# The last three down steps of a fused attention and FFN kernel, token tile by token tile

## The chip, the cores and the metric

One Trainium2 chip, eight cores. Each core computes one sequence of the batch (512 tokens of 512 channels) with all weights, and the cores exchange nothing. The metric is the device time of the slowest core in microseconds, as the median of its runs.

## The reference

Per sequence `x` (512 tokens by 512 channels) and one row `c`; `mod` gives six rows of 512 (`sa, ca, ga, sb, cb, gb`).

```python
mod = (silu(c) @ wmod).reshape(6, 512)
ga, gb = clamp_away_from_zero(ga), clamp_away_from_zero(gb)   # sign kept, magnitude at least 0.25
h = layernorm(x) * (1 + ca) + sa
x = x + ga * attn(h)          # k, v, r = h @ W.T; decayed sums over time; sigmoid(r) * num / den; @ Wo.T
h = layernorm(x) * (1 + cb) + sb
gate, up = split(h @ ternary(w_gate_up).T)                    # 2048 each
hid = silu(gate) * up
hn = hid * rsqrt(mean(hid * hid over the 2048) + 2**-23)      # one factor per token
x = x + gb * (hn @ ternary(w_proj).T)
```

`ternary` replaces each group of 64 weights by -s, 0 or s, where s is the mean magnitude of the group.

## The kernel before, in words

The kernel is written with hand-set orders: each engine has its own instruction stream, and semaphores join them. Four 128-token tiles `t` = 0 to 3 make up the sequence, and the 2048 hidden channels are 16 blocks of 128, `j` = 0 to 15 (`NJ` = 16).

In the FFN part TensorE (PE) goes through the loop over `j`. Two up tiles (`up_tile(2j)` is the gate, `up_tile(2j+1)` the up half; 8 matmuls each, the weights in two float32 parts against h2) fill banks 4 to 6. ScalarE (ACT) takes silu of the first into `sg`, VectorE (DVE) multiplies with the second into `hid` (line 1254). Then the block is split into a high and a low part: `split_hid` on ACT (line 874) writes the high one, `split_hid_lo` on DVE (line 1227) the low one. A down step of block j needs both: `wait_down(j)` waits for `lo_ready`, and `down_tile(j, t)` is 2 matmuls of 128x512 into `bank[t]`, for four token tiles 8 matmuls (line 582). The loop runs the down step of block j - 2 behind the up tiles of block j, so that steps 14 and 15 come behind the loop. A down step releases its slot of `hid_s` (`RING_HID` slots) and of the projection weights.

Besides this, `square` on ACT (line 887) writes the squares of each hid block, and they have to be summed over all blocks. Blocks 0 and 1 start two running sums, `ssq` (even blocks) and `wv` (odd blocks). Blocks 2 to `LAST_BY_DMA` = 11 are added by transfers that GpSimd (POOL) issues with an addition at the destination (`add_squares`, line 1348). Such a transfer waits until the one before it into the same sum has landed: its `wait_ge(sq_added[j % 2], ...)`. On DVE, `join_sums` (line 1234) adds `wv` to `ssq`, and `join_square` (line 1240) adds the squares of blocks 12 to 15 one by one. PE then sums over the 128 partitions (`sum_tokens`, line 594), DVE scales (`ms`, line 1293), POOL takes the power -1/2 (`inv`, line 1359), and each output tile is multiplied by `inv` and by the row of gates (`scale_out`, line 1285) and added to the residual `xs` (`add_residual`, line 1290, or POOL at line 1362). SyncE (SP) stores each tile.

Weights are quantized along the way on ACT and DVE, and a transfer from POOL (`widen`, line 1326) puts the finished bf16 values into float32 places, `wq_gu` or `wq_proj`. POOL's queue carries both the widening transfers and those of the squares, in the order of its program. The last widened blocks are the projection block of steps 12 and 13 and the up block of j = 15; the projection block of steps 14 and 15 is written by DVE itself (line 1019).

## Time and profile before

| | us |
|---|---|
| median of 2 runs (210.36 to 210.72) | 210.54 |
| profiled execution, whole time | 210.13 |
| its span on the slowest core (core 5) | 208.3 |
| spans of its cores | 192.7 to 208.3 |
| PE busy on core 5, share of the span | 190.3, 91% |
| DVE busy on core 5, share of the span | 174.7, 84% |
| ACT busy on core 5, share of the span | 133.5, 64% |

The span runs from the first to the last instruction of a core; the time of the execution is 1.8 us more. Stretches of the span are given in us from its start, on core 5 unless another core is named.

### The profile page before, as it was taken

The page shows a single profiled execution, that of the slowest core. Times are in us where ns is not written, and L with a number is a line of the kernel's source. Part 1 is how long each engine was busy: PE and PEld are TensorE (multiplying, and loading weights), DVE is VectorE, ACT ScalarE, POOL GpSimd, SP SyncE. Part 2 cuts the span into 40 slices and gives each one's busy share as a digit, 9 for nine tenths or more (in the row PEclk, how much of TensorE's full clock was granted, in tenths as well). Part 3 has the DMA queues.
Part 4 walks back from the last instruction along what each step waited for, and adds up shares of the span by engine and source line. Part 5 has one row for each costly group of instructions (what it writes and reads, how often), then busy time and mean ns, then how long its engine had stood idle before and what let it go on. Part 6 is the DMA issues. An engine that isn't in the chain of part 4 may idle for free.

```text
span 208.3 us, 2422 instructions; the slowest of 8 cores (192.7 to 208.3 us)
## 1 busy us (share of the span) xinstructions
PE 190.3 (91%) x752; PEld 135.8 (65%) x752; DVE 174.7 (84%) x265; ACT 133.5 (64%) x208; POOL 43.4 (21%) x50
## 2 busy tenths in 40 slices
PE   1997999999999957899699999999999999999970
PEld 0882478877844415667466777777778777888850
DVE  2687899998689399999999999799888697897753
ACT  3438715885562447989998898788879697223400
POOL 1200060617040020110220412141221053030051
PEclk9999988888888885688888888888888888889997
DMA  6899999950339930036977699794808095544005
GB/s 118 248 313 350 312 337 313 302 210 22 102 108 267 302 128 0 0 101 204 300 243 265 148 305 305 177 339 140 252 9 245 0 264 149 143 163 92 0 0 201
DMA packets 13646, 38.96 MB, mean 187 GB/s; under 512 B 1601, under 2 KB 1601, under 8 KB 13506
## 3 DMA queue, kind: packets, MB, share of 16 engines
q1 hardware_dynamic: 9170, 25.18, 39.3%
q0 software_dynamic: 4464, 13.63, 22.6%
q8 instruction: 6, 0.10, 0.2%
q14 instruction: 6, 0.05, 0.1%
HBM read 24.12 MB, written 1.05 MB: 121 GB/s over the span
## 4 chain that ended last, share of the span: by engine, by line
PE 73%; DVE 10%; DMA 5%; ACT 5%; SPq 3%; issue 2%; POOL 1%; DVEq 0%; ACTq 0%
PE bank L558 26%; PE bank L582 14%; PE bank L527 14%; PE bank L533 7%; PE bank L476 6%; DMA wmod_sb<-in_wmod_t 5%; PE bank L495 4%; DVE wmod_sb L963 2%; DVE xn L1285 1%; DVE ln_st L945 1%; ACT q_abs L712 1%; DVE wq_gu L1019 1%; ACT q_scale L734 1%; PE bank L483 1%; DVE q_abs L1007 1%
## 5 line engine op out<-in xcount | busy, mean ns | idle before, releaser
L558 PE MATMUL bank<-h,wq_gu 128*128 128x512 f32 x240 | 68.9, 443 | 0.0
L558 PEld LDWEIGHTS bank<-h,wq_gu 128*128 128x128 f32 x240 | 51.5, 216 | 9.5
L734 ACT ACTIVATE q_scale<-bank 128x512 bf16<-128x512 f32 x48 | 28.7, 598 | 22.0 <-PE bank L476 22.0
L582 PE MATMUL bank<-wq_proj,hid_s 128*128 128x512 f32 x128 | 40.2, 458 | 0.0
L582 PEld LDWEIGHTS bank<-wq_proj,hid_s 128*128 128x128 f32 x128 | 27.1, 213 | 4.5
L476 PE MATMUL bank<-q_abs,group_mean 128*128 128x512 bf16 x48 | 21.6, 450 | 2.4 <-ACT q_scale L734 2.4
L527 PE MATMUL bank<-h,kvr_hi 128*128 128x512 f32 x72 | 22.2, 451 | 0.0
L1326 POOL DMA_DIRECT2D wq_gu<-q_abs x14 | 8.8, 635 | 51.4 <-DVE q_abs L1012 51.4
L527 PEld LDWEIGHTS bank<-h,kvr_hi 128*128 128x128 f32 x72 | 15.7, 220 | 3.5 <-issue 0.3
L963 DVE CUSTOM_DVE_ANT_0 wmod_sb<-wmod_sb,c_silu 128x512 f32<-128x512 f32 x24 | 16.3, 696 | 1.5 <-DMA wmod_sb<-in_wmod_t 1.5
L903 ACT ACTIVATE sg<-bank 128x512 f32<-128x512 f32 x16 | 9.6, 600 | 12.3 <-PE bank L558 11.8
L533 PE MATMUL bank<-wo_raw,rw 128*128 128x512 f32 x32 | 17.3, 699 | 0.0
L476 PEld LDWEIGHTS bank<-q_abs,group_mean 128*128 128x128 bf16 x48 | 5.1, 106 | 17.0 <-issue 14.2
L1254 DVE TENSOR_TENSOR hid<-bank,sg 128x512 f32<-128x512 f32 x16 | 11.0, 688 | 5.5 <-PE bank L558 5.4
L1007 DVE TENSOR_TENSOR q_abs<-q_abs,q_mask 128x2048 bf16<-128x2048 bf16 (+1 forms) x14 | 15.0, 1069 | 0.6
L993 DVE TENSOR_TENSOR q_scale<-q_scale,q_abs 128x2048 bf16<-128x2048 bf16 (+1 forms) x14 | 14.9, 1068 | 0.2
L997 DVE TENSOR_TENSOR q_mask<-q_scale,q_abs 128x2048 bf16<-128x2048 bf16 (+1 forms) x14 | 14.9, 1066 | 0.1
L1001 DVE TENSOR_TENSOR q_abs<-q_abs,q_scale 128x2048 bf16<-128x2048 bf16 (+1 forms) x14 | 14.9, 1066 | 0.0
L712 ACT ACTIVATE q_abs<-raw 128x1024 bf16<-128x1024 f32 x14 | 14.7, 1053 | 0.0
L874 ACT ACTIVATE hid_s<-hid 128x512 fp32r<-128x512 f32 x16 | 10.1, 632 | 5.9 <-DVE hid L1254 5.9
L1109 DVE RECIPROCAL den<-den 128x512 f32<-128x512 f32 x4 | 13.4, 3338 | 0.0
L533 PEld LDWEIGHTS bank<-wo_raw,rw 128*128 128x128 f32 x32 | 7.1, 222 | 8.9 <-issue 8.7
(102 smaller groups left out, 289.0 us busy)
## 6 DMA issues: line engine op xcount, KB each, us to landing
raw<-in_blocks SPq DMA_DIRECT2D x14, 512.0 KB, 4.5
wq_gu<-q_abs POOLq DMA_DIRECT2D x14, 512.0 KB, 3.7
wmod_sb<-in_wmod_t SPq DMA_DIRECT2D x12, 512.0 KB, 10.5
raw_more<-in_blocks SPq DMA_DIRECT2D x10, 512.0 KB, 5.2
wq_proj<-q_abs POOLq DMA_DIRECT2D x7, 512.0 KB, 3.7
kvr_raw<-in_w_kvr SPq DMA_DIRECT2D x2, 768.0 KB, 15.1
ssq<-hid_sq POOLq DMA_DIRECT2D x5, 256.0 KB, 4.3
wv<-hid_sq POOLq DMA_DIRECT2D x5, 256.0 KB, 5.9
```

The source lines that it names most:

```text
L476: nc.tensor.matmul(bank[MEAN_BANK][:], group_mean[:], abs_block(q)[:, piece * PIECE:(piece + 1) * PIECE], start=True, stop=True).then_inc( ...
L527: mm = nc.tensor.matmul(into[:], (kvr_hi, kvr_lo)[wp][:, c, w, k, :], h[:, hp, k, :], start=first_one, stop=last_one)
L533: mm = nc.tensor.matmul(bank[Y_BANKS[t]][:], rw[:, c, t * P:(t + 1) * P], wo_raw[:, c, :], start=c == 0, stop=c == KD - 1)
L558: mm = nc.tensor.matmul(bank[UP_BANKS[n % 3]][:], wq_gu[:, gu_place(j), k, g, :], h2[:, part, k, :], start=(part == 0 and k == 0), stop=(p ...
L582: mm = nc.tensor.matmul(bank[t][:], hid_s[:, j % RING_HID, part, t * P:(t + 1) * P], wq_proj[:, j // 2 % RING_PROJ, j % 2, :], start=(j == ...
L712: nc.scalar.activation(abs_block(q), raw_block(q), ACT.Abs).then_inc(abs_ready, 1)
L734: nc.scalar.activation(q_scale[:, (q + 1) % RING_SCALE, piece * PIECE:(piece + 1) * PIECE], bank[MEAN_BANK][:], ACT.Copy).then_inc(mean_re ...
L963: nc.vector.tensor_tensor_reduce(w, w, c_silu[:], 1.0, start, ALU.mult, ALU.add, mod[:, n:n + 1]).then_inc(mod_done, 1)
L993: nc.vector.tensor_tensor(scale_unit(n), scale_unit(n), abs_unit(n), ALU.subtract).then_inc(rest_ready, 1)
L997: nc.vector.tensor_tensor(mask_unit(n), scale_unit(n), abs_unit(n), ALU.is_lt).then_inc(mask_ready, 1)
L1001: nc.vector.tensor_tensor(abs_unit(n), abs_unit(n), scale_unit(n), ALU.add).then_inc(value_ready, 1)
L1007: nc.vector.tensor_tensor(abs_unit(n), abs_unit(n), mask_unit(n), ALU.mult).then_inc(masked, 1)
```

## The change

The down steps of blocks 12, 13, 14 and 15 leave the loop (`DOWN_LATE` = 12). Behind the last up tile PE runs step 12 whole, and then for each token tile the matmuls of steps 13, 14 and 15 together, so that the bank of tile 0 is finished first. The sum over the squares (`sum_tokens`) stands behind tile 0 (`SUM_TILE`). `hid_s` has four slots in place of three; to make room the two rows of gates share one tile, `gate_rows`.

The squares of blocks 12 and 13 go by transfers too (`LAST_BY_DMA` = 13). DVE keeps two squares to add (14 and 15) and `join_sums`, which moves behind the product of block 15. The last two DVE instructions of the last projection block move behind the product of block 14.

At the end DVE makes all output tiles: tile 0 is multiplied by the gates ahead of `inv`, then scaled and added in one instruction; tiles 1 to 3 are each scaled, added, and stored alone. POOL adds none, and SP's four stores wait for one semaphore in the order of the tiles.

```diff
-RING_HID = 3
+RING_HID = 4
-LAST_BY_DMA = NJ - 5
+LAST_BY_DMA = NJ - 3
+DOWN_LATE = NJ - 4
+SUM_TILE = 0
...
-            sp.wait_ge(pool_out_ready, 1)
-            sp.dma_start(out_v[0], xs[:, 0]).then_inc(out_out, 16)
-            for n, t in enumerate(VECTOR_OUT):
-                sp.wait_ge(vector_out_ready, n + 1)
+            for t in range(TT):
+                sp.wait_ge(out_ready, t + 1)
                 sp.dma_start(out_v[t], xs[:, t]).then_inc(out_out, 16)
-                if n == 0:
-                    sp.wait_ge(pool_out_ready, 2)
-                    sp.dma_start(out_v[1], xs[:, 1]).then_inc(out_out, 16)
...
-                if j >= 2:
+                if 2 <= j < DOWN_LATE + 2:
                     wait_down(j - 2)
...
+            wait_down(DOWN_LATE)
+            for t in range(TT):
+                mm = down_tile(DOWN_LATE, t)
+            mm.then_inc(down_done, 1)
             wait_down(NJ - 2)
             for t in range(TT):
-                if t == SUM_BESIDE:
+                down_tile(NJ - 3, t)
+                down_tile(NJ - 2, t)
+                if t == 0:
+                    wait_down(NJ - 1)
+                down_tile(NJ - 1, t).then_inc(out_filled, 1)
+                if t == SUM_TILE:
                     pe.wait_ge(bcast_read, 2)
                     pe.wait_ge(sq_joined, NJ - LAST_BY_DMA)
                     sum_tokens(ssq[:]).then_inc(ssq_filled, 1)
-                down_tile(NJ - 2, t)
-            wait_down(NJ - 1)
-            for t in range(TT):
-                down_tile(NJ - 1, t).then_inc(out_filled, 1)
...
+            def join_square(j):
+                dve.wait_ge(sq_ready, j + 1)
+                if j == NJ - 2:
+                    dve.wait_ge(sq_added[j % 2], LAST_BY_DMA // 2 * 16)
+                else:
+                    dve.wait_ge(sq_joined, 2)
+                nc.vector.tensor_tensor(ssq[:], ssq[:], hid_sq[:, j % RING_SQ, :], ALU.add).then_inc(sq_joined, 1)
             def join_sums():
-                for i in range(2):
-                    dve.wait_ge(sq_added[i], (LAST_BY_DMA - i) // 2 * 16)
+                dve.wait_ge(sq_joined, 1)
+                dve.wait_ge(sq_added[1], (LAST_BY_DMA - 1) // 2 * 16)
                 nc.vector.tensor_tensor(ssq[:], ssq[:], wv[:], ALU.add).then_inc(sq_joined, 1)
...
                 if j == NJ - 1:
-                    join_square(LAST_BY_DMA + 2)
+                    join_square(NJ - 2)
...
+                if j == NJ - 2:
                     mask(LAST_UNIT)
                     signed_in_place(LAST_UNIT)
-                if j == NJ - 2:
-                    join_sums()
-                    join_square(LAST_BY_DMA + 1)
...
-            join_square(NJ - 2)
+            join_sums()
             split_hid_lo(NJ - 1)
             join_square(NJ - 1)
...
+            dve.wait_ge(out_filled, 1)
+            nc.vector.tensor_tensor(xn2[:, 0, :], bank[0][:], gate_rows[:], ALU.mult).then_inc(out_scaled, 1)
             dve.wait_ge(ssq_filled, 1)
             nc.vector.tensor_scalar(ms[:], bank[MEAN_BANK][:, 0:TT], 1.0 / HID, RMS_EPS,
                                     ALU.mult, ALU.add).then_inc(ms_ready, 1)
             dve.wait_ge(inv_ready, 1)
-            scale_out(0)
+            nc.vector.scalar_tensor_tensor(out=xs[:, 0], in0=xn2[:, 0, :], scalar=inv[:, 0:1], in1=xs[:, 0],
+                                           op0=ALU.mult, op1=ALU.add).then_inc(out_ready, 1)
             scale_out(1)
+            add_residual(1)
             scale_out(2)
+            add_residual(2)
             scale_out(3)
-            add_residual(2)
             add_residual(3)
```

The instruction order of PE from the up tiles of block 14 on, before. `wq_gu` marks the matmuls of up tiles, `wq_proj` those of down steps, `ones,ssq` the sum over the squares:

```order
L558 MATMUL bank<-h,wq_gu 128x512 x16
L582 MATMUL bank<-wq_proj,hid_s 128x512 x8
L558 MATMUL bank<-h,wq_gu 128x512 x16
L582 MATMUL bank<-wq_proj,hid_s 128x512 x14
L594 MATMUL bank<-ones,ssq 128x1 x4
L582 MATMUL bank<-wq_proj,hid_s 128x512 x10
```

The same place of PE in the change, from the down step of block 11 on:

```order
L574 MATMUL bank<-wq_proj,hid_s 128x512 x8
L550 MATMUL bank<-h,wq_gu 128x512 x32
L574 MATMUL bank<-wq_proj,hid_s 128x512 x14
L586 MATMUL bank<-ones,ssq 128x1 x4
L574 MATMUL bank<-wq_proj,hid_s 128x512 x18
```

The 8 matmuls of step 12 no longer stand between the up tiles of blocks 14 and 15; behind the last up tile 14 matmuls come ahead of the sum as before, and 18 in place of 10 behind it.

DVE from the last projection block on, before, with what each waits for in brackets (`hid<-bank` is the product of a block, `hid_s<-hid,hid_s` the low part, `ssq<-` the joins):

```order
L1007 TENSOR_TENSOR q_abs<-q_abs,q_mask 128x1024 [waits value_ready,mask_ready]
L1019 TENSOR_TENSOR wq_proj<-q_abs,q_sign_first 128x1024 [waits masked,sign_ready,down_done,kvr_filled]
L1227 TENSOR_TENSOR hid_s<-hid,hid_s 128x512 [waits hi_ready]
L1254 TENSOR_TENSOR hid<-bank6,sg 128x512 [waits lo_ready,sq_ready,silu_ready,up_filled]
L1234 TENSOR_TENSOR ssq<-ssq,wv 128x512 [waits sq_added1,sq_added0]
L1240 TENSOR_TENSOR ssq<-ssq,hid_sq 128x512 [waits sq_joined,sq_ready]
L1227 TENSOR_TENSOR hid_s<-hid,hid_s 128x512 [waits hi_ready]
L1240 TENSOR_TENSOR ssq<-ssq,hid_sq 128x512 [waits sq_joined,sq_ready]
L1254 TENSOR_TENSOR hid<-bank5,sg 128x512 [waits lo_ready,sq_ready,silu_ready,up_filled]
L1240 TENSOR_TENSOR ssq<-ssq,hid_sq 128x512 [waits sq_joined,sq_ready]
L1227 TENSOR_TENSOR hid_s<-hid,hid_s 128x512 [waits hi_ready]
L1240 TENSOR_TENSOR ssq<-ssq,hid_sq 128x512 [waits sq_joined,sq_ready]
```

The same place of DVE in the change:

```order
L1227 TENSOR_TENSOR hid_s<-hid,hid_s 128x512 [waits hi_ready]
L1257 TENSOR_TENSOR hid<-bank6,sg 128x512 [waits lo_ready,sq_ready,silu_ready,up_filled]
L1007 TENSOR_TENSOR q_abs<-q_abs,q_mask 128x1024 [waits value_ready,mask_ready]
L1019 TENSOR_TENSOR wq_proj<-q_abs,q_sign_first 128x1024 [waits masked,sign_ready,down_done,kvr_filled]
L1227 TENSOR_TENSOR hid_s<-hid,hid_s 128x512 [waits hi_ready]
L1237 TENSOR_TENSOR ssq<-ssq,hid_sq 128x512 [waits sq_added0,sq_ready]
L1257 TENSOR_TENSOR hid<-bank5,sg 128x512 [waits lo_ready,sq_ready,silu_ready,up_filled]
L1243 TENSOR_TENSOR ssq<-ssq,wv 128x512 [waits sq_added1,sq_joined]
L1227 TENSOR_TENSOR hid_s<-hid,hid_s 128x512 [waits hi_ready]
L1237 TENSOR_TENSOR ssq<-ssq,hid_sq 128x512 [waits sq_joined,sq_ready]
```

The joining of the two sums (`ssq<-ssq,wv`) now stands between the product of block 15 and its low part.

The end of POOL's queue in the change. Before it is the same without the last two transfers (`ssq<-hid_sq` and `wv<-hid_sq`) and with two additions of output tiles at the end:

```order
L1332 DMA wq_proj<-q_abs 128x1024 [waits signed_ready,down_done,kvr_filled]
L1332 DMA wq_gu<-q_abs 128x1024 [waits signed_ready,up_filled]
L1354 DMA wv<-hid_sq 128x512 [waits sq_added1,sq_ready]
L1354 DMA ssq<-hid_sq 128x512 [waits sq_added0,sq_ready]
L1354 DMA wv<-hid_sq 128x512 [waits sq_added1,sq_ready]
L1365 TENSOR_TENSOR inv<-ms,minus_half 128x4 [waits ms_ready]
```

The first `wv` transfer is that of block 11, the last that of block 13, and it waits for the landing of the first.

## Rows read from the trace of the kernel before

**Rows 1.** All cores: span and mean granted clock, three of eight cores.

```profile
core 1: 196.2 us, clock 0.954
...
core 4: 208.1 us, clock 0.833
core 5: 208.3 us, clock 0.838
```

**Rows 2.** Core 5, last stretch: length, busy PE, PEld, DVE, ACT, POOL, clock, DMA.

```profile
188.00:200.00 12.00, 12.00 (x59) 10.06 (x58) 7.83 (x12) 4.03 (x7) 0.49 (x1) 1.00 0.13 24
```

**Rows 3.** Core 5, the chain that ended last: start, duration, what.

```profile
189.82 1.81 PE bank L582 x8
191.64 3.63 PE bank L558 x16
195.26 3.18 PE bank L582 x14
```

**Rows 4.** Core 5, timeline of blocks 13 and 14 on DVE: start, duration, idle before.

```profile
187.08 0.69 DVE L1007 TENSOR_TENSOR q_abs<-q_abs,q_mask 128x1024 bf16<-128x1024 bf16 x1
187.98 1.22 DVE L1019 TENSOR_TENSOR wq_proj<-q_abs,q_sign_first 128x1024 fp32r<-128x1024 bf16 x1 [0.20 <-DVE q_abs L1007]
189.12 0.68 DVE L1227 TENSOR_TENSOR hid_s<-hid,hid_s 128x512 fp32r<-128x512 f32 x1
189.86 0.69 DVE L1254 TENSOR_TENSOR hid<-bank,sg 128x512 f32<-128x512 f32 x1
...
191.46 0.69 DVE L1234 TENSOR_TENSOR ssq<-ssq,wv 128x512 f32<-128x512 f32 x1 [0.90 <-DMA wv<-hid_sq]
```

**Rows 5.** Core 5, timeline of block 15 on DVE, ACT and PE.

```profile
194.88 3.13 PEld L582 LDWEIGHTS bank<-wq_proj,hid_s 128*128 128x128 f32 x14
...
195.30 0.69 DVE L1254 TENSOR_TENSOR hid<-bank,sg 128x512 f32<-128x512 f32 x1 [1.15 <-PE bank L558]
...
196.03 0.63 ACT L874 ACTIVATE hid_s<-hid 128x512 fp32r<-128x512 f32 x1 [1.42 <-DVE hid L1254]
...
196.69 0.69 DVE L1227 TENSOR_TENSOR hid_s<-hid,hid_s 128x512 fp32r<-128x512 f32 x1
197.30 0.69 DVE L1240 TENSOR_TENSOR ssq<-ssq,hid_sq 128x512 f32<-128x512 f32 x1
198.10 1.04 PEld L594 LDWEIGHTS bank<-ones,ssq 128*128 128x128 f32 x8
```

**Rows 6.** Core 5, timeline of the output tiles.

```profile
199.06 2.15 PEld L582 LDWEIGHTS bank<-wq_proj,hid_s 128*128 128x128 f32 x10
199.09 2.56 PE L582 MATMUL bank<-wq_proj,hid_s 128*128 128x512 f32 x10
...
200.65 2.73 DVE L1285 SCALAR_TENSOR_TENSOR xn<-bank,inv,gb_rows 128x512 f32<-128x512 f32 x4 [1.22 <-POOL inv L1359]
201.48 2.49 POOL L1362 TENSOR_TENSOR xs<-xn,xs 128x512 f32<-128x512 f32 x2 [0.94 <-DVE xn L1285]
202.78 0.35 SPq L455 DMA_DIRECT2D out<-xs  x1
203.29 1.83 DVE L1290 TENSOR_TENSOR xs<-xn,xs 128x512 f32<-128x512 f32 x2
...
205.41 0.45 SPq L458 DMA_DIRECT2D out<-xs  x1
```

**Rows 7.** Core 5, POOL's last transfers: start, duration of the issue.

```profile
184.96 0.55 POOL L1326 DMA_DIRECT2D wq_gu<-q_abs  x1
185.48 0.92 POOL L1348 DMA_DIRECT2D wv<-hid_sq  x1
```

**Rows 8.** Issue to landing, core 5: last two widening transfers, then the last `wv`.

```profile
DMA to landing us min/median/max: 2.9/4.1/5.3
DMA to landing us min/median/max: 5.9/5.9/5.9
```

**Rows 9.** The same for core 4's last `wv`.

```profile
DMA to landing us min/median/max: 4.3/4.3/4.3
```

More of the change, by code:

```diff
@@ L177, in attn_ffn_block @@
         c_silu = keep("c_silu", [P, D], F32)
-        ga_rows = keep("ga_rows", [P, D], F32)
+        gate_rows = keep("gate_rows", [P, D], F32)
         ident = keep("ident", [P, P], F32)
@@ L281, in attn_ffn_block @@
         out_scaled = sem("out_scaled")
-        vector_out_ready = sem("vector_out_ready")
-        pool_out_ready = sem("pool_out_ready")
+        out_ready = sem("out_ready")
         def gu_place(j):
@@ L743, in take_gate @@
                 act.wait_ge(bcast_filled, n + 1)
+                if n > 0:
+                    act.wait_ge(wo_scaled, KD)
                 nc.scalar.activation(rows[:], bank[into][:], ACT.Copy).then_inc(bcast_read, 1)
@@ L819, in _ @@
             take_mean(0, 1)
-            take_gate(0, ga_rows, BCAST_BANK)
+            take_gate(0, gate_rows, BCAST_BANK)
             abs_and_sign(1)
@@ L907, in _ @@
                 if j == GATE_BESIDE:
-                    take_gate(1, gb_rows, MEAN_BANK)
+                    take_gate(1, gate_rows, MEAN_BANK)
                 for q, piece in pieces[0:1] if j > 1 else ():
@@ L1228, in split_hid_lo, with join_sums @@
                                         hid_s[:, j % RING_HID, 0, :].bitcast(F32), ALU.subtract).then_inc(lo_ready, 1)
-            def join_sums():
-                for i in range(2):
-                    dve.wait_ge(sq_added[i], (LAST_BY_DMA - i) // 2 * 16)
-                nc.vector.tensor_tensor(ssq[:], ssq[:], wv[:], ALU.add).then_inc(sq_joined, 1)
             def join_square(j):
                 dve.wait_ge(sq_ready, j + 1)
-                dve.wait_ge(sq_joined, j - LAST_BY_DMA)
+                if j == NJ - 2:
+                    dve.wait_ge(sq_added[j % 2], LAST_BY_DMA // 2 * 16)
+                else:
+                    dve.wait_ge(sq_joined, 2)
                 nc.vector.tensor_tensor(ssq[:], ssq[:], hid_sq[:, j % RING_SQ, :], ALU.add).then_inc(sq_joined, 1)
+            def join_sums():
+                dve.wait_ge(sq_joined, 1)
+                dve.wait_ge(sq_added[1], (LAST_BY_DMA - 1) // 2 * 16)
+                nc.vector.tensor_tensor(ssq[:], ssq[:], wv[:], ALU.add).then_inc(sq_joined, 1)
             for j in range(NJ):
@@ L1284, in scale_out @@
                 dve.wait_ge(out_filled, t + 1)
-                nc.vector.scalar_tensor_tensor(out=xn2[:, t, :], in0=bank[t][:], scalar=inv[:, t:t + 1], in1=gb_rows[:],
+                nc.vector.scalar_tensor_tensor(out=xn2[:, t, :], in0=bank[t][:], scalar=inv[:, t:t + 1], in1=gate_rows[:],
                                                op0=ALU.mult, op1=ALU.mult).then_inc(out_scaled, 1)
@@ L1289, in add_residual @@
                 dve.wait_ge(out_scaled, t + 1)
-                nc.vector.tensor_tensor(xs[:, t], xn2[:, t, :], xs[:, t], ALU.add).then_inc(vector_out_ready, 1)
+                nc.vector.tensor_tensor(xs[:, t], xn2[:, t, :], xs[:, t], ALU.add).then_inc(out_ready, 1)
+            dve.wait_ge(bcast_read, 2)
+            dve.wait_ge(out_filled, 1)
+            nc.vector.tensor_tensor(xn2[:, 0, :], bank[0][:], gate_rows[:], ALU.mult).then_inc(out_scaled, 1)
             dve.wait_ge(ssq_filled, 1)
@@ L1339, in _ @@
                 pool.wait_ge(prod_done, 3 + k // 3)
-                nc.gpsimd.tensor_tensor(wo_raw[:, k, :], wo_raw[:, k, :], ga_rows[:], ALU.mult).then_inc(wo_scaled, 1)
+                nc.gpsimd.tensor_tensor(wo_raw[:, k, :], wo_raw[:, k, :], gate_rows[:], ALU.mult).then_inc(wo_scaled, 1)
             root(2, TT, TT + 2)
@@ L1359, in _ @@
             nc.gpsimd.tensor_tensor(inv[:], ms[:], minus_half[:], ALU.pow).then_inc(inv_ready, 1)
-            for t in POOL_OUT:
-                pool.wait_ge(out_scaled, t + 1)
-                nc.gpsimd.tensor_tensor(xs[:, t], xn2[:, t, :], xs[:, t], ALU.add).then_inc(pool_out_ready, 1)
 def kernel(L0_attn_x, L0_attn_Wk, L0_attn_Wv, L0_attn_Wr, L0_attn_Wo, L0_attn_time_decay, L0_attn_time_first,
```

6 lines of the change are left out of this document (1 added, 5 removed).

## The prediction

> **What bounds the kernel now.** First the spans of the cores [rows 1]: core 5 ends last, at 208.3 us, with core 4 beside it at 208.1, and both have a mean granted clock of 0.83 to 0.84 against 0.954 on core 1, which is done at 196.2. The change neither adds nor removes a matmul, so I leave these 12 us where they are and work on core 5. Near its end the clock is back: from 188 to 200 us it is 1.00, the level of 2.4 GHz, and PE is busy 12.00 of 12.00 us [rows 2]. So until the sum over the squares PE has no hole to close.
>
> Next the chain that ended last [rows 3]. It is PE from up tile to down step to up tile, until the up tiles of block 15 end at 195.26. Behind that the timeline tells more than the chain [rows 5]. The product of block 15 starts at 195.30, the high part at 196.03, the low part at 196.69, the last square is added at 197.30 and done at 197.99, and PE's weight load for the sum starts at 198.10. PE had 14 matmuls for this time, whose loads run to 194.88 + 3.13 = 198.01. Both ways reach 198.10 within 0.1 us. Then comes a stretch in which PE is not the limit [rows 6]: the four scalings start at 200.65, though the loads of PE's last matmuls end at 201.21 and the matmuls at 201.65. Four scalings by DVE, two additions by POOL, two by DVE; the last addition ends at 203.29 + 1.83 = 205.12, and the last store is issued at 205.41. From there to the end of the span are 2.9 us of storing. The whole tail is 198.10 to 205.41 plus storing, and this is where the change acts.
>
> **The down step of block 12 moves.** PE does the same matmuls in another order. The up tiles of block 15 come 1.81 us sooner [rows 3] and end at 193.45. Before, the down step gave cover to three things, which are now exposed.
>
> First, the weights of these up tiles. The widening transfer starts at 184.96 [rows 7]; the slower of the last two took 5.3 us [rows 8], which is 190.26, and PE now wants them where the down step of block 12 began: 189.82 by the chain [rows 3], and its loads run 0.38 ahead (194.88 to 195.26 [rows 3, 5]), so at 189.44. That would be 0.8 us of waiting in front of the up tiles. I come back to what it costs.
>
> Second, DVE. The product of block 14 stays at 189.86, since it waits for PE. Behind it come 0.61 us (the spacing of independent additions, 196.69 to 197.30 [rows 5]), the masking, 0.90 to the signs, 1.14 to the low part of block 14 [rows 4], and 0.61 each for this low part and for the square of block 14. So the product of block 15 starts at 189.86 + 0.61 + 0.90 + 1.14 + 0.61 + 0.61 = 193.73, not at 193.49. DVE costs 0.24 of the 1.81 us. The high part follows 0.73 later, the low part 0.66 after that [rows 5]: 194.46 and 195.12, if nothing stands in the way.
>
> Third, the two squares that go to transfers. This removes one addition of DVE (0.69) and makes room, but not on the path. What it adds is a wait in front of the low part: the joining of the sums now stands between product and low part, and wants the transfer of block 13 at 193.73 + 0.61 = 194.34. That transfer goes into the same sum as that of block 11, and POOL issues it only when that one has landed. Block 11's is issued at 185.48 [rows 7] and took 5.9 us [rows 8]: it lands at 191.4, as DVE's wait of 0.90 us up to 191.46 shows too [rows 4]. So block 13's starts at 191.4, however soon its squares are ready.
>
> How long it takes alone no row shows. The first of the two widening transfers, with nothing ahead of it, took 2.9 us, of which the issue is 0.55 as for the other: 2.35 from the end of the issue [rows 7, 8]. With 0.92 for the issue of squares that is 0.92 + 2.35 = 3.3 us. The bounds are 2.9 (the fastest row) and 5.9 (the slowest of these). I take 3.3, because the queue is empty but for block 12's squares; it lands at 194.7.
>
> The Trainium skill (DMA: Bandwidth & Descriptors, section "Anatomy of one DMA") says that a transfer issued by GpSimd has a fixed cost of about 2.0 us besides its bytes at 436 GB/s, most of it for the confirmation of the landing. By it, as an estimate, 256 KB take 2.6 us behind the issue and 3.5 us with it, so that the transfer would land at 194.9, 0.2 us later than in my sum; the forecast would be 209.6 in place of 209.5. It speaks against putting such a transfer close in front of a wait.
>
> So the joining starts at 194.75, the low part at 195.36, and the last square is added from 195.97 to 196.66. **PE behind the last up tile.** Its loads go on at 194.88 - 1.81 = 193.07. After 12 matmuls at 0.224 (3.13 by 14 [rows 5]) it stands at 195.75 and waits for the low part of block 15, until 196.1. Two matmuls more, 196.6; then the sum waits for the last square, and starts 0.11 after its end, as before: 196.77. That is 1.33 us sooner than 198.10. Of the 1.81 us, 0.24 went to DVE's queue and 0.24 to the transfer.
>
> **The end.** From the sum's load to the first scaling are 200.65 - 198.10 = 2.55 us, through `ms` and POOL's power, and nothing in this changes: `inv` serves at 199.32. Tile 0 was multiplied by the gates ahead of it, at about 197.1, under PE's sum, so this costs nothing; without that cover it would be 0.7. Then DVE has seven instructions in a row: tile 0, and scale and add for tiles 1 to 3. A scaling takes 0.68 (2.73 by 4 [rows 6]). An instruction that needs the result of the one just before starts later than an independent one: 0.90 in place of 0.61 with the masking, where 0.20 were idle [rows 4]. For the three additions I take 0.8 behind their scaling, and 0.61 from an addition to the next scaling. So the last addition starts at 199.32 + 0.68 + 0.8 + 0.61 + 0.8 + 0.61 + 0.8 = 203.62 and ends at 204.31. PE has 18 matmuls behind the sum: its loads end at 196.77 + 0.96 + 18 x 0.215 (2.15 by 10 [rows 6]) = 201.6, and the last tile is filled 0.44 later, at 202.04. The last scaling wants it at 202.82, so PE is late for nothing, by a margin of 0.8 us.
>
> POOL's two additions end at 201.48 + 2.49 = 203.97, and DVE's two took 1.83 us beside them in place of 1.3 [rows 6]. This 0.5 us goes away. The Trainium skill (SBUF — State Buffer, section "Who interferes with whom") says that a DVE instruction with two inputs in SBUF and a GpSimd one that reads SBUF exclude each other; the rows agree (1.83 against 1.3). By that rule DVE's seven instructions run free in the change, and the sum above holds.
>
> **The stores.** The last one was issued 0.29 us after its addition, because three stood close together; one alone follows in 0.06 (POOL's first tile, done at 201.48 + 2.49 by 2 = 202.72, issued at 202.78). In the change they are 1.4 us apart, so the last issue is at 204.4 against 205.41. That is 1.0 us less, and storing is as long as before. The rest has one answer: the wider `hid_s` and the shared row of gates move addresses only, and the wait for `wo_scaled` is for work of the attention part, done long before.
>
> The sum is 1.81 - 0.24 - 0.24 = 1.33 to the sum over the squares, and -0.3 behind it (4.99 us from `inv` to the end of the last addition against 4.47 before, less 0.2 at the store): 1.0 us. On the profiled execution 210.13 - 1.0 = 209.1; the median of the runs is 0.4 above it, so I say **209.5 us**. That is 0.5% less, and within 2%, about what a measurement of this kernel can tell from no change.
>
> **Rivals.** *No wait for the transfer.* On core 4 block 11's transfer took 4.3 us in place of 5.9 [rows 9]. Then block 13's lands over a microsecond sooner, and DVE never waits. The low part is 0.24 sooner, so the gain is 1.25 in place of 1.0; with 0.7 in place of 0.8 for each of the three dependent additions it is 1.55. That gives 209.0 to 209.3. For it speaks core 4; against it that the slower of the two cores counts. Chance 0.25.
>
> *The transfer of block 13 takes the place of the wait that was removed.* It decides from a landing at 195.7 on: every microsecond behind 194.3 delays joining, low part, the last down steps and the sum, one for one. With 4.3 us it lands at 195.7, the low part starts at 196.4, and the gain is zero: 210.5. With 5.9 us it lands at 197.3 and the low part starts at 197.95, 2.6 us later than in my sum: 212.1, slower than before by 1.6 us. The same queue gave 5.9 to a transfer of this size on this core, with others ahead of it. Chance 0.2 for about 210.5, 0.08 for 211 and more.
>
> *The weights of block 15 come late.* If they land at 190.26, the up tiles end at 194.3 and the product of block 15 starts then, 0.6 later than in my sum. Joining starts at 194.95 and everything behind it is 0.2 later: 209.7. This lies in the range of the forecast.
>
> *PE becomes the bound.* If the matmuls of the tail ran at 0.81 of the clock, each would take 0.26 in place of 0.215: 18 of them 0.8 us more, which the margin of 0.8 just takes, and 12 ahead of it 0.5. That gives 209.8 to 210.3. Against it is the 1.00 from 188 us on. Chance 0.07.
>
> *The clock of cores 4 and 5 itself.* If the other order, or anything else, had these cores granted the clock of core 1, up to 12 us would go: about 198. Nothing in the change aims at it; the cause of the low clock can't be read from these rows. Chance 0.05.
>
> **How the numbers follow.** The forecast, 209.5 with its own spread of 0.3, has a chance of 0.35. Range: from 208.5 (no wait, short additions, the lower end of the runs) to 211.2 (transfer late by a microsecond and a half). Outside are the latest landings and the clock. Faster by over 2% is under 206.3, only the clock gives that: 0.05. Slower by over 2% is over 214.8, two late transfers in a row: 0.02. Within 2%: 0.93.
>
> **What would show it.** In the profile after: the up tiles of block 15 end 1.8 us sooner counted from the up tiles of block 14; DVE's joining of the sums directly behind the product of block 15, with a short wait for the transfer into `wv`; PE's first hole in the last 20 us, 0.3 us long, ahead of the third step of tile 0; the sum over the squares 1.3 us sooner; seven DVE instructions in 5 us behind `inv`; four stores 1.4 us apart. I am wrong if POOL's last transfer lands later than 1.4 us behind the product of block 15, if it is issued before block 11's has landed, or if the last addition waits for PE.

## The result and the profile after

| | before | after |
|---|---|---|
| median of the runs, us | 210.76 (12 runs, 210.27 to 211.26) | 209.13 (14 runs, 208.58 to 210.17) |
| ratio of after to before, 95% interval | | 0.9934 (0.9911 to 0.9958) |
| profiled execution, us | 210.13 | 208.68 |
| its span on the slowest core, core 5 both times | 208.3 | 206.9 |

By the ratio 1.4 us are gone (0.9 to 1.9), by the medians 1.6, against 1.0 in the forecast. The experiments below ran where the cores had a mean clock of 0.94 and more, so that the kernel before takes about 196 us there in place of 210.8, and their ratios and ranges leave out the few slow runs, those with the low clock on a die or over 1.5% above the fastest of their kernel. Each is compared with runs of the kernel before on the same chip.

The cores of the profile after, two of eight, answer to [rows 1]. The mean clock of core 5 is what it was.

```profile
core 4: 205.8 us, clock 0.841
core 5: 206.9 us, clock 0.838
```

The timeline of core 5 after, from the up tiles of block 14 on (start, duration, what, idle time ahead and what ended it), answers to [rows 4 to 7]:

```profile
186.36 0.91 POOL L1354 DMA_DIRECT2D wv<-hid_sq  x1
186.44 7.22 PEld L550 LDWEIGHTS bank<-h,wq_gu 128*128 128x128 f32 x32
186.66 7.42 PE L550 MATMUL bank<-h,wq_gu 128*128 128x512 f32 x32
...
191.24 0.85 POOL L1354 DMA_DIRECT2D wv<-hid_sq  x1 [3.08 <-DMA wv<-hid_sq]
...
194.33 0.69 DVE L1257 TENSOR_TENSOR hid<-bank,sg 128x512 f32<-128x512 f32 x1
194.93 0.69 DVE L1243 TENSOR_TENSOR ssq<-ssq,wv 128x512 f32<-128x512 f32 x1
195.05 0.63 ACT L874 ACTIVATE hid_s<-hid 128x512 fp32r<-128x512 f32 x1 [1.62 <-DVE hid L1257]
...
195.72 0.69 DVE L1227 TENSOR_TENSOR hid_s<-hid,hid_s 128x512 fp32r<-128x512 f32 x1
196.32 0.68 DVE L1237 TENSOR_TENSOR ssq<-ssq,hid_sq 128x512 f32<-128x512 f32 x1
196.53 0.31 PEld L574 LDWEIGHTS bank<-wq_proj,hid_s 128*128 128x128 f32 x2 [0.15 <-issue]
197.12 0.97 PEld L586 LDWEIGHTS bank<-ones,ssq 128*128 128x128 f32 x8 [0.29 <-issue]
...
198.04 4.33 PE L574 MATMUL bank<-wq_proj,hid_s 128*128 128x512 f32 x18
...
199.53 0.75 DVE L1301 SCALAR_TENSOR_TENSOR xs<-xn,inv,xs 128x512 f32<-128x512 f32 x1 [1.15 <-POOL inv L1365]
200.20 0.75 DVE L1286 SCALAR_TENSOR_TENSOR xn<-bank,inv,gate_rows 128x512 f32<-128x512 f32 x1
200.31 4.49 SPq L453 DMA_DIRECT2D out<-xs  x4
200.98 0.69 DVE L1291 TENSOR_TENSOR xs<-xn,xs 128x512 f32<-128x512 f32 x1
...
203.75 0.69 DVE L1291 TENSOR_TENSOR xs<-xn,xs 128x512 f32<-128x512 f32 x1
```

The joining of the sums (line 1243) starts 0.60 behind the product of block 15, without a wait. PE's holes ahead of the third step of tile 0 and of the sum are 0.15 and 0.29 us. The 32 up matmuls run through.

The two executions differ before the late steps begin: the weight loads of the up tiles of block 14 start at 186.44, and before they started about 0.8 us sooner. This is no steady loss, as on core 4 they start at 185.13 before and at 185.12 after. So I count from there (A), to the load for the sum over the squares (B), to the first scaling by `inv` (C), to the end of the last addition (E), to the end of the span. For the kernel before, A is this row of core 5:

```profile
185.62 3.78 PEld L558 LDWEIGHTS bank<-h,wq_gu 128*128 128x128 f32 x16
```

| us | A to B | B to C | C to E | E to end | A to end |
|---|---|---|---|---|---|
| before, core 5 (from [rows 5, 6]) | 12.48 | 2.55 | 4.47 | 3.18 | 22.68 |
| after, core 5 | 10.68 | 2.41 | 4.91 | 2.46 | 20.46 |

On this core the end is 2.2 us shorter: 1.8 by the sum being sooner, -0.4 by DVE's seven instructions, 0.7 by the stores, and 0.1 behind the sum. The 0.8 us that this core lost earlier take the span back to 1.4.

The middle of this execution ran at the low clock on cores 4 to 7 alone. Cores 0 to 3 had means of 0.96 and more, and there both waits of the prediction occur. On core 0 PE's loads wait 0.53 us for the weights of block 15 (0.52 to 0.57 on the four cores), and the joining waits 0.51 us for the transfer (0.40 to 0.51):

```profile
171.36 3.59 PEld L550 LDWEIGHTS bank<-h,wq_gu 128*128 128x128 f32 x16
171.80 0.54 POOL L1332 DMA_DIRECT2D wq_gu<-q_abs  x1
...
175.48 3.52 PEld L550 LDWEIGHTS bank<-h,wq_gu 128*128 128x128 f32 x16 [0.53 <-DMA wq_gu<-q_abs]
...
180.66 0.69 DVE L1243 TENSOR_TENSOR ssq<-ssq,wv 128x512 f32<-128x512 f32 x1 [0.51 <-DMA wv<-hid_sq]
```

The transfer of these weights is issued 0.44 us behind A on cores 0 to 3 and 0.6 to 0.7 us ahead of A on cores 4 to 7 (on core 5 at 185.83). At the low clock PE comes to this place late, and POOL's queue is ahead of it.

### The profile page after: what moved, and what is told of

It is laid out like the page before. It is cut to its first block, busy times and chain, and to the rows that moved or that the text cites. A ratio compares the mean times of both kernels' runs of the same rounds, so it can differ in the third digit from the quotient of the medians.

```text
span 206.9 us, 2422 instructions; the slowest of 8 cores (191.0 to 206.9 us)
## 1 busy us (share of the span) xinstructions
PE 191.4 (92%) x752; PEld 137.3 (66%) x752; DVE 174.1 (84%) x265; ACT 133.3 (64%) x208; POOL 42.6 (21%) x50
## 4 chain that ended last, share of the span: by engine, by line
PE 66%; DVE 9%; ACT 7%; DMA 7%; issue 7%; SPq 2%; POOL 1%; POOLq 1%; ACTq 0%; DVEq 0%
PE bank L550 22%; PE bank L519 14%; PE bank L574 11%; PE bank L525 7%; PE bank L468 6%; DMA wmod_sb<-in_wmod_t 5%; PE bank L487 4%; DMA wv<-hid_sq 2%; DVE wmod_sb L963 1%; DVE ln_st L945 1%; ACT q_abs L709 1%; ACT hf L758 1%; ACT q_scale L731 1%; PE bank L475 1%; DVE xs L1291 1%
## 5 line engine op out<-in xcount | busy, mean ns | idle before, releaser
L731 ACT ACTIVATE q_scale<-bank 128x512 bf16<-128x512 f32 x48 | 28.7, 598 | 21.6 <-PE bank L468 21.5
L468 PE MATMUL bank<-q_abs,group_mean 128*128 128x512 bf16 x48 | 21.6, 450 | 2.4 <-ACT q_scale L731 2.4
L519 PE MATMUL bank<-h,kvr_hi 128*128 128x512 f32 x72 | 22.2, 451 | 0.0
```

The costliest lines, as they stand in the source:

```text
L468: nc.tensor.matmul(bank[MEAN_BANK][:], group_mean[:], abs_block(q)[:, piece * PIECE:(piece + 1) * PIECE], start=True, stop=True).then_inc( ...
L519: mm = nc.tensor.matmul(into[:], (kvr_hi, kvr_lo)[wp][:, c, w, k, :], h[:, hp, k, :], start=first_one, stop=last_one)
L731: nc.scalar.activation(q_scale[:, (q + 1) % RING_SCALE, piece * PIECE:(piece + 1) * PIECE], bank[MEAN_BANK][:], ACT.Copy).then_inc(mean_re ...
```

## The experiments

Every kernel ran on all 8 cores; "in the tail" means from A to the end on the slowest core of its profile. The table gives the ratio to the kernel before on the same chip with its 95% interval, and the difference in us that it makes of 196. Runs e1 to e4 shared one chip, e0, e5, e8 and e9 another, e6 and e10 to e12 a third, so a difference between two rows is one of two ratios.

| kernel | ratio | interval | us | A to B | B to C | C to E | E to end |
|---|---|---|---|---|---|---|---|
| the change again (e0) | 0.9909 | 0.9864 to 0.9954 | -1.8 | 12.50 | 2.40 | 4.92 | 2.40 |
| output part alone (e1) | 0.9986 | 0.9942 to 1.0029 | -0.3 | 13.56 | 3.08 | 4.91 | 2.48 |
| change with old output part (e2) | 0.996 | 0.9922 to 0.9998 | -0.8 | 11.18 | 2.48 | 4.79 | 3.38 |
| low part first (e3) | 0.9924 | 0.9883 to 0.9964 | -1.5 | 11.67 | 2.40 | 4.92 | 2.40 |
| transfer held back (e4) | 1.0166 | 1.0105 to 1.0227 | +3.3 | 15.42 | 3.47 | 6.34 | 2.45 |
| squares 12, 13 by DVE (e5) | 1.0018 | 0.9986 to 1.005 | +0.4 | 12.27 | 2.41 | 4.91 | 2.45 |
| sum behind tile 1 (e6) | 1.0022 | 0.9987 to 1.0058 | +0.4 | 12.35 | 2.53 | 4.91 | 2.45 |
| step 12 in the loop (e8) | 1.0017 | 0.998 to 1.0054 | +0.3 | 12.29 | 2.41 | 5.99 | 2.43 |
| POOL's queue in new order (e9) | 0.9871 | 0.9835 to 0.9906 | -2.5 | 10.68 | 2.41 | 4.91 | 2.42 |
| e8 with its hole filled (e10) | 0.9987 | 0.9947 to 1.0026 | -0.3 | 12.28 | 2.41 | 4.92 | 2.41 |
| before, squares of 11 first (e11) | 1.0006 | 0.9976 to 1.0037 | +0.1 | 13.66 | 2.55 | 4.47 | 3.28 |
| weights first only (e12) | 0.9934 | 0.9896 to 0.9972 | -1.3 | 11.21 | 2.41 | 4.91 | 2.52 |

A profile is one execution, and A to B holds the waits for weights that it happened to have, so the ratios decide and the tail says where to look. Most cores of each profile had neither a late landing nor the low clock in the tail, and on these A to the end agrees closely: 22.5 to 22.9 us in the kernel before (its cores at the full clock), 22.7 to 22.9 in e1, 21.6 to 21.9 in e2, 20.9 to 21.1 in the change (e0), 21.4 to 21.6 in e3, 22.0 to 22.2 in e5, e8 and e10, 22.2 to 22.3 in e6, 20.9 to 21.0 in e12 and 20.4 to 20.7 in e9. I call these the ordinary cores.

**Which part of the change gains?** e1 puts the output part into the kernel before, e2 takes it out of the change.

```diff
 # e1, on the kernel before
+            dve.wait_ge(out_filled, 1)
+            nc.vector.tensor_tensor(xn2[:, 0, :], bank[0][:], gb_rows[:], ALU.mult).then_inc(out_scaled, 1)
             dve.wait_ge(inv_ready, 1)
 # ... then tile 0 scaled and added, scale_out(t) and add_residual(t) for t = 1, 2, 3; POOL adds none,
 # ... and SP's four stores wait for one semaphore in the order of the tiles
```

> The kernel before with only the output part of the change: DVE multiplies tile 0 by the gates ahead of inv, then seven instructions in a row, POOL adds no tile, each tile stored alone. PE's order and the squares are as before. Theory A (the output part gains only because the change has bank 0 filled early): here DVE has to make all eight passes over tiles behind the sum, against six before with two more on POOL, so the last addition ends about 0.5 us later than before and the store gives back 0.25: 0.2 to 0.7 us slower than the kernel before. Rival B (the output part is a gain of its own, through POOL's additions no longer holding DVE's and the spaced stores): 0.3 to 0.8 us faster than the kernel before.

> The change with the output part of the kernel before: four scalings by DVE, two additions by POOL, two by DVE, stores as before. PE's late down steps and the squares by transfers stay. Theory A: the sum over the squares comes 1.8 us sooner as in the change, but the last scaling waits for PE's last tile (filled 2.8 us behind the first scaling in the change), then come two additions and the close stores, so that the gain against the kernel before is 0.6 to 1.2 us, less than the 1.4 of the change. Rival B (the output part carries the gain): equal to the kernel before within 0.3 us. Rival C (the output part gives nothing): 1.4 us faster than the kernel before, as the change.

e1 came out between the two theories, at the kernel before within its interval (-1.1 to +0.6 us). Its profile shows why: bank 0 is filled late there, and DVE waits for it.

```profile
185.79 0.69 DVE L1292 TENSOR_TENSOR xn<-bank,gb_rows 128x512 f32<-128x512 f32 x1 [0.94 <-PE bank L577]
186.61 0.75 DVE L1295 SCALAR_TENSOR_TENSOR xs<-xn,inv,xs 128x512 f32<-128x512 f32 x1
```

From B to E it needs 7.99 us against 7.02 before, and the stores give 0.7 back: 0.3 us slower in the tail. e2 kept 0.8 us, as theory A had it, and the wait that was forecast for the last scaling is there:

```profile
189.77 0.75 DVE L1292 SCALAR_TENSOR_TENSOR xn<-bank,inv,gate_rows 128x512 f32<-128x512 f32 x1 [0.61 <-PE bank L580]
190.44 1.28 DVE L1297 TENSOR_TENSOR xs<-xn,xs 128x512 f32<-128x512 f32 x2
```

By the ratios the order of PE and the output part are each worth less alone (0.8 and 0.3 us) than together (1.8), but the intervals overlap. The ordinary cores say the same more sharply: about 0.9 us and nothing alone, 1.6 together.

**Is the late step 12 what brings the sum forward?** e8 leaves it in the loop, e10 fills the hole that this opens, and e5 gives the squares of blocks 12 and 13 back to DVE.

```diff
 # e8
-DOWN_LATE = NJ - 4
+DOWN_LATE = NJ - 3
-            wait_down(DOWN_LATE)
 # ... the whole step behind the loop goes
 # e10, besides
                 if t == 0:
+                    pe.wait_ge(hid_ready, NJ - 1)
+                    hold_clock(12, HOLD_BANKS[0])
                     wait_down(NJ - 1)
 # e5, with the joins in the order that its expectation gives
-LAST_BY_DMA = NJ - 3
+LAST_BY_DMA = NJ - 5
```

> The change with the down step of block 12 left between the up tiles of blocks 14 and 15, the last three steps by token tiles as in the change. PE then has 4 matmuls (0.9 us) behind the last up tile before it needs the low part of block 15, which takes 2.1 us, and the sum over the squares needs the last square 0.7 us after that. Theory A (step 12 behind the up tiles is what brings the sum forward): the sum comes about 3.0 us behind the last up tile, 1.8 us later than in the change, with a hole of 1.2 us and one of 0.5 us in PE: 1.3 to 2.0 us slower than the change. Rival B (the late step brings nothing, since the weights and the transfer are waited for instead): within 0.4 us of the change.

> The variant with step 12 left in the loop, in whose profile PE has a hole of 1.4 us ahead of the third step of tile 0 and then runs 18 matmuls in 5.95 us in place of 4.35, at a granted clock of 0.50 to 0.65; here 12 matmuls of 128x128 that nobody reads fill the hole. Theory A (of the 1.8 us that this variant loses against the change, the hole itself moves the sum by little and the clock costs the rest): PE's last 18 matmuls take 4.4 us again, and the kernel is 0.8 to 1.6 us faster than with the open hole, so about 0.8 to 1.5 us faster than the kernel before. Rival B (the hole is the loss, the clock changes nothing for the end): as with the open hole, so equal to the kernel before within 0.4 us.

> The change with the squares of blocks 12 and 13 added by DVE as before: the two sums and block 12 are joined ahead of the product of block 15, block 13 between product and low part (in the time of the high part), and blocks 14 and 15 one after the other behind the low part. POOL issues no transfer for blocks 12 and 13. Theory A (the last square of block 14 costs one more addition behind the low part): the sum over the squares comes 0.6 us later than in the change: 0.3 to 0.8 us slower than the change. Rival B (the transfer of block 13 is late often enough that DVE's additions are the better way): the same as the change or up to 0.5 us faster.

e8 lost 2.1 us against the change: theory A, a little above its range. A to B is 12.29 us on all 8 cores, the same as in the kernel before at the full clock; that is 1.1 us more than on the ordinary cores of the change (11.2) and 1.6 more than in a tail without any wait for weights (e9's 10.68). So without the late step 12 the sum comes no sooner than before. And e8 has something that no theory of the change had. The rows of e8, core 4, and then the window behind its hole (length, busy PE, PEld, DVE, ACT, POOL, clock, DMA):

```profile
182.07 0.30 PEld L574 LDWEIGHTS bank<-wq_proj,hid_s 128*128 128x128 f32 x2 [1.75 <-issue]
...
183.58 5.95 PE L574 MATMUL bank<-wq_proj,hid_s 128*128 128x512 f32 x18
...
188.21 0.75 DVE L1282 SCALAR_TENSOR_TENSOR xn<-bank,inv,gate_rows 128x512 f32<-128x512 f32 x1 [0.99 <-PE bank L574]
```

```profile
184.00:188.00 4.00, 4.00 (x12) 3.09 (x11) 2.11 (x3) 0.00 (x0) 1.03 (x1) 0.57 0.17 66
```

Behind a hole of 1.4 us (1.75 in the loads) the granted clock was 0.57 from 184 to 188, which is the lower of the two levels (1.2 GHz) for most of it, and the 18 matmuls took 5.95 us in place of 4.35. DVE then waits 0.99 us for a tile. This was so on 3 of the 8 cores. In e10, where 12 small matmuls fill 0.84 us of the hole and leave 0.7, all 8 cores take 4.4 us for the 18 matmuls:

```profile
182.98 0.84 PE L593 MATMUL bank<-group_mean 128*128 128x128 bf16 x12
...
185.98 4.35 PE L574 MATMUL bank<-wq_proj,hid_s 128*128 128x512 f32 x18
```

In the time it gained 0.6 us against e8, with intervals that overlap, where 0.8 to 1.6 were expected; at 0.3 us faster than the kernel before it fits rival B as well. Each is one profile, and 5 of e8's 8 cores kept the clock with the hole open, so that the filling kept it on the other 3 is likely but not shown. Of e8's 2.1 us the later sum is 1.1 on ordinary cores, and the low clock adds 1.1 from C to E on the cores that it hits; what it costs in the median is not settled.

e5 lost 2.1 us against the change where 0.3 to 0.8 were expected. In the tails it stands 1.1 us behind e2, whose PE waited as long (0.52 us) for the weights: the product of block 15 starts 0.6 us later from A (8.68 against 8.08), behind more additions in DVE's queue, one more square behind the low part is 0.8, and 0.4 that e2 waited for its transfer goes off. Against the ordinary cores of the change it is 1.1 us too. The other microsecond of the ratios these rows do not explain. PE's loads wait 1.10 us for the sum, and on one of the 8 cores the 18 matmuls took 5.98 us:

```profile
183.32 0.69 DVE L1227 TENSOR_TENSOR hid_s<-hid,hid_s 128x512 fp32r<-128x512 f32 x1
183.93 1.48 DVE L1234 TENSOR_TENSOR ssq<-ssq,hid_sq 128x512 f32<-128x512 f32 x2
...
185.53 0.97 PEld L586 LDWEIGHTS bank<-ones,ssq 128*128 128x128 f32 x8 [1.10 <-issue]
```

The transfers of squares are thus a needed part of the gain: by the ratio, late step 12 without them is no faster than the kernel before (-0.3 to +1.0 us).

**What does a late transfer cost?** e4 holds the last transfer of squares back, e3 puts the low part ahead of the joining.

```diff
 # e4, in add_squares of POOL
                 pool.wait_ge(sq_ready, j + 1)
+                if j == LAST_BY_DMA:
+                    pool.wait_ge(up_filled, 2 * NJ)
 # e3, on DVE
-            join_sums()
             split_hid_lo(NJ - 1)
+            join_sums()
             join_square(NJ - 1)
```

> The change with the last transfer of squares (block 13) held back by POOL until the last up tile is done. Issued then, at the time when the product of block 15 starts, it lands 3.3 us later, where DVE wants it 0.6 us behind the start of the product plus a short queue: the joining, the low part, the third step of tile 0 and the sum over the squares all wait about 2.5 us. Theory A (each microsecond behind the time at which the joining wants it is paid in full): 2.1 to 2.7 us slower than the change, so 0.7 to 1.3 us slower than the kernel before. Rival B (PE's 18 matmuls behind the sum and the stores take up a part): 1.0 to 1.8 us slower than the change, about the kernel before. Rival C (the wait is hidden): equal to the change.

> The change with the low part of block 15 ahead of the joining of the sums on DVE. In the change's profile the joining did not wait for the transfer (it landed 0.4 us sooner), and the low part cannot start before the high part is done, 0.1 us behind the joining. Theory A (the joining costs nothing where it stands): the low part starts at most 0.1 us sooner but the last square is joined 0.6 us later, so the sum comes 0.5 us later: 0 to 0.6 us slower than the change, so 0.8 to 1.4 us faster than the kernel before. Rival B (in many executions and on some cores the transfer is late and holds the low part and with it PE's last down steps): faster than the change by 0.3 us or more, so at least 1.8 us faster than the kernel before.

e4 is 5.0 us slower than the change (e0), twice what theory A said. The rows of its core 3, and the window behind the hole:

```profile
183.12 0.69 DVE L1243 TENSOR_TENSOR ssq<-ssq,wv 128x512 f32<-128x512 f32 x1 [3.19 <-DMA wv<-hid_sq]
...
184.53 0.50 PEld L574 LDWEIGHTS bank<-wq_proj,hid_s 128*128 128x128 f32 x2 [3.03 <-issue]
...
187.12 6.32 PE L574 MATMUL bank<-wq_proj,hid_s 128*128 128x512 f32 x18
```

```profile
187.00:193.50 6.50, 6.44 (x20) 4.81 (x19) 3.74 (x7) 0.00 (x0) 1.03 (x1) 0.67 0.21 81
```

DVE waits 3.19 us and PE 3.03, and this wait is paid: A to B is 2.9 us longer than on core 0 of e0, whose weights came as late, which is close above theory A's price. Then the clock falls on all 8 cores: the 18 matmuls take 5.7 to 7.1 us in place of 4.4. On this core B to C takes 1.1 us more and C to E 1.4 us more, since DVE now waits for PE's tiles. These 2.5 us are what theory A left out. The Trainium skill (TensorE: Matmul & The Clock Gate, section "Part 1: The HAM clock gate") says that the gate sets the clock by how busy PE has been; the rows of e4 and e8 agree, with 0.67 and 0.57 granted behind the holes, and 1.00 on the same cores ahead of them.

e3 is at 0.9924 with the change at 0.9909; the intervals overlap. It gained 1.5 us, close above theory A; rival B (late transfers cost the change in many executions) would have needed 1.8 and more, which its interval (0.7 to 2.3) does not exclude. Its sum starts 1.0 us later than in the tail of e9, with 0.5 of waiting for weights in it.

**What was lost in e0?** On the slowest core of the change's second profile, PE waits for the last up tiles' weights:

```profile
176.58 3.51 PEld L550 LDWEIGHTS bank<-h,wq_gu 128*128 128x128 f32 x16 [1.92 <-DMA wq_gu<-q_abs]
...
181.56 0.69 DVE L1243 TENSOR_TENSOR ssq<-ssq,wv 128x512 f32<-128x512 f32 x1 [0.31 <-DMA wv<-hid_sq]
```

> The changed kernel once more, beside the three others on one chip. Theory: 1.0 to 1.8 us faster than the kernel before whatever clock the cores are granted in the middle of the program, since the gain is made in the last 25 us, where the granted clock was 1.00 on the slowest core. Rival: where all cores have the full clock from block 12 on, the weights of the last up tiles and the transfer of block 13 land late by about 0.5 and 0.4 us (both were seen in runs of variants), and the gain is only 0.5 to 1.0 us.

The gain of 1.8 us fits the theory; the waits of the rival are there too, though not its price. On 3 of the 8 cores the transfer of these weights landed 5.0 us from its issue, and A to the end is 22.3 to 22.5 us; on the others it landed after 3.6 to 3.7, PE's loads waited about 0.5, and A to the end is 20.9 to 21.1. Since step 12 moved, nothing covers this. e9 takes POOL's queue into new order, e12 only half of that, e11 the other half in the kernel before.

```diff
 # e9, on POOL; `last` is true for the last pair of widening transfers, whose second is that of the up weights
+                if last:
+                    add_squares(j - 1)
...
-                        widen(SINGLE + 2 * (u // 3 - 1))
-                        widen(SINGLE + 2 * (u // 3 - 1) + 1)
+                        first_of_pair = SINGLE + 2 * (u // 3 - 1)
+                        for q in (first_of_pair + 1, first_of_pair) if last else (first_of_pair, first_of_pair + 1):
+                            widen(q)
-                if 2 < j <= LAST_BY_DMA + 1:
+                if 2 < j <= LAST_BY_DMA + 1 and not last:
 # e12: the exchange of the two widen alone; e11: the add_squares alone, on the kernel before
```

> The change with another order in POOL's queue alone: the squares of block 11 go ahead of the last two widening transfers, and of these two the weights of the last up tiles go ahead of the projection block, which the late step 12 no longer needs early. Theory A (PE waits 0.5 us for the weights of the last up tiles, and DVE 0.4 us for the transfer of block 13, whenever the cores run at the full clock): both waits go, 0.5 to 0.9 us faster than the change. Rival B (these waits are covered by the DVE queue in front of the product of block 15): within 0.2 us of the change. Rival C (the projection block lands late instead): slower than the change, with PE waiting ahead of step 12.

> The change with only one half of the new order in POOL's queue: the weights of the last up tiles go ahead of the projection block, the squares of block 11 stay behind both. Theory A (the weights are the wait that costs, on some cores up to 1.9 us): nearly all of the gain of the full new order, so 2.2 to 3.2 us faster than the kernel before. Rival B (the transfer of block 13 into the sum costs as much): half of the gain, 1.6 to 2.2 us faster than the kernel before, and DVE waits 0.3 us or more for it.

> The kernel before with the squares of block 11 issued ahead of the last two widening transfers; the order of these two is kept. Theory A (the order of POOL's queue matters only where step 12 and the joining stand as in the change): within 0.4 us of the kernel before. Rival B (DVE's joining of the sums waited up to 1.5 us for these squares before too, and that reaches the end): 0.5 us or more faster than the kernel before.

e9 is the fastest kernel, 2.5 us (1.8 to 3.2) faster than the kernel before. Against the change that is 0.7 us, with intervals that overlap; its six runs lie within 192.93 to 194.15, against 193.29 to 195.59 for ten of the change. Its core 5:

```profile
170.56 0.56 POOL L1332 DMA_DIRECT2D wq_gu<-q_abs  x1 [5.49 <-DVE q_abs L1012]
170.68 7.21 PEld L550 LDWEIGHTS bank<-h,wq_gu 128*128 128x128 f32 x32
...
174.33 0.86 POOL L1354 DMA_DIRECT2D wv<-hid_sq  x1 [1.77 <-ACT hid_sq L887]
...
178.57 0.68 DVE L1257 TENSOR_TENSOR hid<-bank,sg 128x512 f32<-128x512 f32 x1
179.17 0.68 DVE L1243 TENSOR_TENSOR ssq<-ssq,wv 128x512 f32<-128x512 f32 x1
```

The last transfer of squares now waits for its squares (ACT), not for an older transfer; the up matmuls run through, and the joining follows at once. The new order also covers late landings: on cores 2 and 5 the projection block landed 5.1 and 5.0 us from its issue in place of 3.7, and A to B is 10.7 us there as on the six others. e12 removes only the first of the waits and is not better than the change (0.9934 against 0.9909). Its 1.3 us (0.5 to 2.0) lie below both ranges that were expected; the wait of its rival B is there, as DVE waits 0.62 us for the other transfer:

```profile
180.25 0.69 DVE L1243 TENSOR_TENSOR ssq<-ssq,wv 128x512 f32<-128x512 f32 x1 [0.62 <-DMA wv<-hid_sq]
```

e11 is at 1.0006 (-0.5 to +0.7 us): the kernel before has nothing of this to gain that its runs can show, since its joining, where the landing is not late, does not wait at all.

**How much reserve has the end?** e6 sets `SUM_TILE = 1`, so that six matmuls more stand ahead of the sum.

> The change with the sum over the squares behind tile 1 in place of tile 0: six matmuls, 1.3 us, later. The last instructions of DVE follow inv in a row, with a reserve of 0.6 us at PE's last tile. Theory A (the end is set by DVE's seven instructions behind inv): all of the 1.3 us is paid, 1.1 to 1.5 us slower than the change. Rival B (PE's last tile or the stores set the end): at most 0.6 us slower.

It is 2.2 us slower than the change, with intervals that allow 0.7 to 3.8. Without its wait of 0.57 us for weights its tail is 21.7 us, 1.25 more than that of e9 (20.4): theory A, all of the delay is paid. Its ordinary cores give 1.2 more than those of the change. Rival B's 0.6 us lies outside the intervals, if only just. What the ratio has above 1.5 us is not explained.

## Why the prediction was right, and where its steps missed

The direction and the place were right, and the size lies near: 1.0 us forecast, 1.4 (0.9 to 1.9) measured, 209.13 in place of 209.5. That it lies so near is in part luck: on core 5 the tail gained 2.2 us, twice the 1.0 of the sum, and 0.8 of it had been lost ahead of A. Step by step:

- **The up tiles of block 15 come 1.81 us sooner, DVE's queue costs 0.24.** Right. Counted from A they come 2.0 us sooner, of which 0.2 is the clock (below). They end at 194.08 and the product starts at 194.33; the order in the queue is the one that was counted.
- **The joining waits for the transfer, 0.24 us.** This step missed on the slowest core. On core 5 block 11's transfer had taken 5.9 us [rows 8], and I took this for the value of the core; after, it took 4.4, like core 4 before [rows 9]. POOL issued the next one at 191.24, it landed 3.3 us later, at 194.5, and the joining wanted it at 194.93. The 3.3 us of a transfer with nothing ahead of it are what was forecast:

```profile
DMA to landing us min/median/max: 3.3/3.3/3.3
```

  The 3.5 us that the prediction estimated from the Trainium skill (DMA: Bandwidth & Descriptors, section "Anatomy of one DMA") would have been near too: behind the issue of 0.85 us the transfer took 2.4 us, against 2.6 by the page's figures, an estimate. The right reading of [rows 8] was: a landing that is late by 1.3 to 1.6 us on some cores of an execution, not on a certain core. The rival "no wait for the transfer" is what happened on the slowest core, and its time (209.0 to 209.3) holds the measured median. On cores 0 to 3 the joining did wait, with the same landings (4.3 to 4.4 us): there POOL issued block 11's transfer 0.97 us behind A (core 0), on core 5 0.08 ahead of it. That the wait depends on the clock of the middle of the program, the prediction did not see.
- **The sum 1.33 us sooner.** 1.80 in the profile. 0.24 is the transfer, about 0.2 the clock, which rose a little sooner in this execution (32 loads in 7.22 us, against 16 in 3.78 before).
- **The end costs 0.3.** C to E is 4.91, forecast 4.99; a scaling takes 0.75 both before and after, and the prediction's 0.68 is the distance to the next instruction, which was 0.67; the additions came 0.78 behind their scalings in place of 0.8. That DVE's two additions are slow beside POOL's was right as well: in e2 they follow POOL's, and the two take 1.28 us in place of 1.83. But the stores gave 0.72 in place of 0.23: besides the queue (0.29), the last one was over sooner, 2.4 us behind its own issue against 2.9 before. The prediction had storing "as long as before"; a store alone is done sooner than the last of three, and this term was mis-sized by 0.5 us. e1, with the same output part, has 2.48 from E to the end as well.
- **The weights of block 15 late: 0.2 us.** Where the middle of the program has the full clock, this rival was underestimated. PE's loads waited 0.5 to 0.6 us on the slowest cores of e2, e3, e5 and e6 and 1.9 to 2.0 on those of e0 and e4, and the change loses about 0.7 us by this and the transfer together (e9 against e0; 0.5 on ordinary cores).
- **The rival on the slower side** was right in its mechanism and wrong in its price. I had said one for one behind 194.3; in e4 the sum came 2.9 us later, and 5.0 us were paid, because the clock was low behind PE's hole.
- **PE becomes the bound** was kept apart from this, as a clock that happens to be low; in e4 it follows from the other rival, on all 8 cores.
- The reserve of 0.8 us at PE's last tile was 0.6 us (filled at 202.37, scaled at 202.98), and nothing waited.

Still open is why a transfer lands 1.3 us and more later on some cores. It hit the kernel before as well (5.9 us on core 5; 5.1 to 5.8 for the last pair on core 7 of e11) and no run took its cause apart. Open as well is which part of e8's and e5's loss in the median is the clock.

## What to carry to other kernels

When a step is moved to bring work forward, list what it covered: here it hid a weight transfer and an accumulating transfer, and both became the next waits. Reordering the DMA queue to the new order of need was worth about 0.7 us on top of 1.8 by the ratios (their intervals overlap), and 0.5 to 2.0 in the tails, the most where a landing was late. A hole in PE ahead of its last matmuls can cost more than its length (2.9 us of delay became 5.0 in e4), so a wait must be priced with the clock behind it. Where only a few cores run at the low clock, read a fast core too: it shows waits that the slowest core hides.

## What was not expected of the hardware

- Behind a hole of 3.0 us in PE the granted clock was 0.67 over the next 6.5 us on one core, and 18 matmuls took 5.7 to 7.1 us in place of 4.4 on all 8 cores (e4). Behind 1.4 us the 18 matmuls took 5.9 to 6.0 us on 3 of 8 cores (e8), behind waits of its loads of 0.5 and then 1.1 us on 1 of 8 (e5), and behind a wait of its loads of 0.9 (e3) or the 0.1 to 0.4 and 0.3 of the change on none. Each is one execution.
- Two transfers of one queue, issued 0.54 us apart, land 1.3 us apart (2.9 and 3.7 us from their issues). Most landings repeat within 0.1 us over cores; a few are 1.3 us and more later.
